# Gathers of the second relation and the pair pass with a bound, into buffers cleared by VectorE

## What was changed

The gathers of the compact table in the second relation and in the pair pass are given a bound of `NONE - 1` and pass over what lies beyond it. As nothing is then written to those rows of the buffer, VectorE clears half 0 of the four buffers at the start of either pass, and again each time that a group has been used; the gather waits for that count (`z_room`) instead of for the buffer's user. The other passes' gathers are as before.

```diff
+            if q["kind"] in ("R2", "P"):
+                c["z_room"].total += 4 + Q
...
-                def gather(name, dst, table, index, n):
+                def gather(name, dst, table, index, n, end=None):
+
+                    bound = {} if end is None else dict(bounds_check=end - 1, oob_is_err=False)
                     for k in range(G):
                         pool.indirect_dma_start(
                             out=dst(k), out_offset=None, in_=table,
-                            in_offset=bass.IndirectOffsetOnAxis(ap=index[:, n * G + k:n * G + k + 1], axis=0)
+                            in_offset=bass.IndirectOffsetOnAxis(ap=index[:, n * G + k:n * G + k + 1], axis=0), **bound
                         ).then_inc(rings[name][n % 4].sem, 16)
...
                 elif kind == "R2":
                     for n in range(Q):
-                        after("z_made", n - 3)
-                        gather("z_in", lambda k, n=n: Z[n % 4][:, 0, k, :], q["table"][:, :], csrcI, n)
+                        after("z_room", n + 1)
+                        gather("z_in", lambda k, n=n: Z[n % 4][:, 0, k, :], q["table"][:, :], csrcI, n, NONE)
...
                         if n < Q:
-                            after("s_made", n - 3)
-                            gather("z_in", lambda k, n=n: Z[n % 4][:, 0, k, :], q["table"][:, :], csrcI, n)
+                            after("z_room", n + 1)
+                            gather("z_in", lambda k, n=n: Z[n % 4][:, 0, k, :], q["table"][:, :], csrcI, n, NONE)
...
                 elif kind == "R2":
+                    for r in range(4):
+                        sig(vec.memset(Z[r][:, 0, :, :], 0.0), "z_room")
+
...
                             lift(now, bank[1], ht[now.r % 2], b1, room)
+
+                            sig(vec.memset(Z[now.r][:, 0, :, :], 0.0), "z_room")
...
                 elif kind == "P":
+                    for r in range(4):
+                        sig(vec.memset(Z[r][:, 0, :, :], 0.0), "z_room")
+
...
                         if e:
                             mark(e, "expanded")
+                        if now:
+
+                            after("s_made", now.n + 1)
+                            sig(vec.memset(Z[now.r][:, 0, :, :], 0.0), "z_room")
```

More of the change, by code:

```diff
@@ L256, in build @@
                  "fix_moved", "hs_moved", "n_squared", "n_rooted", "n_eased2"],
-            dve=["csrc_made", "u_taken", "picked", "marked", "leaky", "leaky2", "leaky3", "d_biased", "weighed",
+            dve=["z_room", "u_taken", "picked", "marked", "leaky", "leaky2", "leaky3", "d_biased", "weighed",
                  "halved", "quartered", "reduced", "msg_made", "s_made", "sq_summed", "sq_summed2", "inverted",
@@ L278, in build @@
             "rank": ["counted"],
-            "R1": ["turned", "moved", "csrc_made", "u_taken", *rel],
+            "R1": ["turned", "moved", "z_room", "u_taken", *rel],
             "R2": ["more_turned", "more_moved", "z_made", "eased", "leaky", "d_made", "d_biased", *rel],
@@ L722, in _ @@
                         after("turned", n - 3)
-                        after("csrc_made", n - 3)
+                        after("z_room", n - 3)
                         gather("z_in", lambda k, n=n: XR[n % 4][:, k, :], XC[0:N, :], srcI, n)
@@ L1164, in do @@
                             arrived("z_in", now)
-                            sig(vec.tensor_copy(csrcI[:, cols(now)], XR[now.r][:, :, D]), "csrc_made")
+                            sig(vec.tensor_copy(csrcI[:, cols(now)], XR[now.r][:, :, D]), "z_room")
                     steps(dve, 2, do)
                 elif kind == "R2":
+                    for r in range(4):
+                        sig(vec.memset(Z[r][:, 0, :, :], 0.0), "z_room")
                     def do(g, after=after, sig=sig, free=free, weigh=weigh, tree=tree, pick=pick, lift=lift):
```

## The program it belongs to

```python
def _rel_graph_conv(h, src, dst, etype, basis, coeff, loop_w, bias):
    W = jnp.einsum('rb,bio->rio', coeff, basis)
    XW = jnp.einsum('ni,rio->rno', h, W)
    m = XW[etype, src]
    agg = jax.ops.segment_sum(m, dst, num_segments=h.shape[0])
    return agg + h @ loop_w + bias
...
h = _rel_graph_conv(x, src, dst, ...1)          # the first relation
h = leaky_relu(h)
h = _rel_graph_conv(h, src, dst, ...2)          # the second relation
x = _layernorm(x + h)
# the pair layer
p1 = jnp.tanh(x @ pp_W + pp_b)
pair = jnp.concatenate([p1[src], p1[dst]], axis=-1)
h = ((pair @ pi_W1 + pi_b1) @ pi_W2).reshape(-1, H, 8)
i2 = jnp.tanh(jnp.einsum('ecb,eb->ec', h, edge_attr_8) @ ii_W + ii_b)
x = _layernorm(x + x.at[src].add(i2))
# then three message layers, each a segment_sum over dst, a norm, and a third relation
```

## Where the time went without the edit

| what | value |
|---|---|
| measured time | 8375.12 us |
| the profiled execution's own time | 8364.76 us |
| its span | 8363.1 us |
| busy in the span: PE, DVE, POOL, ACT | 5867.7, 4759.4, 5459.9, 2469.0 us |
| software DMA queue | 208480 packets, 148.00 MB, 18.1% of 16 engines |
| second relation's first and last gather | about 1941 and 2937 us |
| pair pass | about 3000 to 4345 us |

### Profiler output for the unedited kernel

The page is one execution under the profiler, slowest core; times in us unless marked ns, Lnnn a source line. Parts: engine busy times, 40 slices in busy tenths (PEclk is TensorE's granted clock), DMA queues, the critical chain, the costliest instruction groups (busy, mean ns, idle before and its releaser), DMA issues. The chain is left out here.

```text
span 8363.1 us, 128408 instructions
## 1 busy us (share of the span) xinstructions
PE 5867.7 (70%) x31522; PEld 3980.9 (48%) x31522; DVE 4759.4 (57%) x9305; ACT 2469.0 (30%) x5342; POOL 5459.9 (65%) x5169
## 2 busy tenths in 40 slices
PE   0476003886777778888867777877997997899644
PEld 0254002665555544333435555556776665555433
DVE  3656752663444446666657777763442333999544
ACT  0244000111111135555535555442221222222232
POOL 0477777776777758888877666635564554555477
PEclk9999555667888879999988889888998998999655
DMA  3254221333444445555545655547776776655343
GB/s 154 70 170 157 63 63 29 76 75 69 89 92 90 90 87 110 104 110 104 110 92 159 155 152 158 152 121 151 186 188 131 176 177 138 149 145 144 101 126 106
DMA packets 793262, 1006.92 MB, mean 120 GB/s; under 512 B 210755, under 2 KB 422851, under 8 KB 792863
## 3 DMA queue, kind: packets, MB, share of 16 engines
q1 hardware_dynamic: 577322, 829.04, 30.9%
q0 software_dynamic: 208480, 148.00, 18.1%
q10 hardware_dynamic: 7316, 28.33, 0.8%
HBM read 640.09 MB, written 364.69 MB: 120 GB/s over the span
## 5 line engine op out<-in xcount | busy, mean ns | idle before, releaser
L715 POOL DMA_INDIRECT Z<-A,mapI x1960 | 1951.7, 996 | 1040.9 <-PE bank L1838 513.0
L745 POOL DMA_INDIRECT A<-sums,tgtI x392 | 644.1, 1643 | 151.7 <-issue 117.9
L689 POOL DMA_INDIRECT big<-pay,hI x392 | 378.2, 965 | 421.0 <-DVEq L893 291.1
L1838 PEld LDWEIGHTS bank<-ident,Z 128*128 128x128 f32 x3136 | 488.7, 223 | 236.7 <-issue 236.7
L715 POOL DMA_INDIRECT Z<-A,srcI x392 | 430.5, 1098 | 246.7 <-DVE sR L1255 146.2
L1012 DVE TENSOR_TENSOR aux<-wide,coef 128x512 f32<-128x512 f32 x392 | 252.2, 685 | 515.8 <-PE wide L1816 515.8
L1885 PE MATMUL bank<-ident,big 128*64 128x128 f32 x784 | 104.2, 416 | 615.6 <-DMA big<-XC,srcI 613.5
L697 POOL DMA_INDIRECT XC<-slotF,mapI x392 | 424.9, 1084 | 141.8 <-issue 127.6
L715 POOL DMA_INDIRECT Z<-A,slotF x392 | 407.4, 1039 | 119.4 <-issue 119.4
L1838 PE MATMUL bank<-ident,Z 128*128 128x128 f32 x3136 | 482.8, 305 | 0.0
L1836 PE MATMUL bank<-cin,wna 128*128 128x512 f32 x588 | 348.9, 677 | 183.8 <-DMA Z<-A,mapI 63.4
(11 more groups left out here) (360 smaller groups left out, 14870.8 us busy)
## 6 DMA issues: line engine op xcount, KB each, us to landing
rows<-lrow SPq DMA_DIRECT2D x392, 256.0 KB
A<-sums SPq DMA_DIRECT2D x588, 128.0 KB
Z<-A SPq DMA_DIRECT2D x588, 128.0 KB, 3.8
Z<-A,mapI POOLq DMA_INDIRECT x1960
XC<-big SPq DMA_DIRECT2D x97, 260.0 KB
A<-coef ACTq DMA_DIRECT2D x1, 25088.0 KB
X1s<-hout SPq DMA_DIRECT2D x98, 256.0 KB
rows<-srow SPq DMA_DIRECT2D x98, 256.0 KB
```

The costliest lines, as they stand in the source:

```text
L689: pool.indirect_dma_start(out=pg[:, t, :, :].rearrange("p e f -> p (e f)"), out_offset=None, in_=pay[:, :], in_offset=bass.IndirectOffsetO ...
L715: pool.indirect_dma_start(out=dst(k), out_offset=None, in_=table, in_offset=bass.IndirectOffsetOnAxis(ap=index[:, n * G + k:n * G + k + 1] ...
L745: pool.indirect_dma_start(out=A3[:, :], out_offset=bass.IndirectOffsetOnAxis(ap=tgtI[:, m * G + k:m * G + k + 1], axis=0), in_=sums[m % 4] ...
L1838: ins = te.matmul(col(ps, k), col(Z[g.r].rearrange("p h k d -> p (h k d)"), k), ident[:, :], start=False, stop=k == G - 1)
```

## Expected

The prediction took GpSimd's issue of indirect DMAs to bound both changed passes. With the clears in idle time and no gain from fewer rows, 0.02 us on each of 784 gathers added 16 us: 8390 us, range 8280 to 8560 us.

## Measured

The kernel needs nearly the same time, 0.47% more.

The changed kernel took 8422.05 us (median of 8 runs, 8408.73 to 8438.73) against 8379.5 us of the kernel before: a ratio of 1.0047, 95% interval 1.0029 to 1.0064. Measured once more beside the experiments it was 8432.26 us against 8405.02 us, 1.0033 (1.0020 to 1.0046). It is slower by 27 to 43 us. The kernel before differs from session to session (8376 to 8405 us in the median), so each ratio is taken against its own session.

A forecast was written before the change was run, and what follows sets the result against it.

The forecast's parts named there:

- GpSimd sets the pace: Second relation and pair pass: GpSimd's indirect DMA issues set the pace, 10.18 us and 13.47 us a group; nothing moves off it.
- Fewer rows do not shorten an issue: Bounded gathers: issue is what costs; a DMA over 98 partitions took 955 ns, no less than one over 128.
- The price of the bound: The 784 gathers of both passes: unknown cost of a bound on each, taken as 0.02 us, 16 us.
- The other side that the prediction named: Comparing and skipping lengthens each of 784 issues by 0.25 us: 196 us, 8570 us; slower given 0.38.
- The clears fall into idle time: VectorE, both passes: 200 memsets of about 0.25 us, 50 us, fall into its idle time.
- the microsecond allowed for: Starts of the two passes: about a microsecond each.
- Fewer bytes give nothing: Both passes: some two thirds of rows passed over, DMA engines read less, but no gain counted in 8390 us.
- the way to a gain: Pair pass: if transfers stretch issues, fewer rows relieve 0.15 us on each of 784, 118 us, about 8260 us; faster given 0.2.
- The sum: Whole kernel: the price of a bound per gather times 784, 16 us, giving 8390 us.

## Afterwards

### Why the prediction was right, and which term it mis-sized

Predicted were 8390 us, in a range of 8280 to 8560 us, and no change beyond 0.5% as the likeliest; measured were 8422.05 us against 8379.5 us, 0.47% slower by the ratio and 0.51% by the medians, at the edge of that.

**The main cause.** A bound makes a gather's issue on GpSimd longer, 1.00 us instead of 0.945 us in the median of the second relation, and GpSimd sets the pace of both passes. With the bound alone, set so that no row is passed over, and nothing cleared, the kernel was 0.68% slower by the ratio and 0.76% by the medians (8468.91 us against 8405.02 us). With the clears alone it was unchanged (8402.85 us). With the bound on all eight gathers of a group in the second relation instead of four, that pass took 1029.2 us, against 1014.3 us with four and 995.9 us with none.

**GpSimd sets the pace.** Right. In the second relation it issues, before and after, without a pause but for 0.30 us between two instructions, and the pass grew by 20.7 us, which is the growth of its busy time there (758.21 us to 778.94 us). In the pair pass it waits besides for 34 us of 1344 us before, and for 28 us of 1356 us after.

**Fewer rows do not shorten an issue.** Right, though the rows that the prediction named do not show it: by them a gather over 98 partitions took 0.955 us and a usual one 0.996 us in the mean. That mean is raised by stretched gathers; the median in the second relation is 0.945 us. The bounded gathers of the second relation took 1.002 us in the median with 64% of the rows passed over and with none. The Trainium skill's page "DMA: Bandwidth & Descriptors", section "SWDGE vs HWDGE vs iDMA", says that a DMA issued from GpSimd has its descriptors computed by code on one of its cores. The trace agrees in so far as the time is spent in the instruction and not in the transfer, and it puts 0.057 us on the bound.

**The price of the bound.** Mis-sized: this is the term that failed. It was set at 0.02 us a gather, 16 us for 784. It measured 0.057 us (1.002 less 0.945), which is 45 us; with all eight gathers of a group bounded it was 0.052 us, 41 us for as many. The other side that the prediction named, 0.25 us for comparing and skipping, was over four times too large.

**The clears fall into idle time.** Right in the second relation, where the pass took 996.5 us with them and 995.9 us without. In the pair pass it holds for their own 0.27 us but not for what they shift: with the bound they lengthened it by 9 us (1347.4 us without clears, 1356.4 us with). Moved behind the additions by which VectorE sums an earlier group's products, into its wait for the gather, they cost nothing in the trace of the pass (1346.7 us). The times of the whole kernel, 1.0032 of the kernel before with the clear moved and 1.0033 to 1.0047 with it in place, do not tell the two apart. At the start of the pair pass GpSimd waited 2.81 us for the clears, where it had waited 2.18 us before: the microsecond allowed for was enough.

**Fewer bytes give nothing.** Wrong, and this hid the error above. The pair pass took 1383.3 us with a bound that passes nothing over and 1347.4 us with the one that passes 64% over, both without clears (the second leaves old values in the rows passed over). The prediction had named stretched issues in the pair pass as the way to a gain, but put them down to transfers in flight, and it took the 1.38 us of an average issue there, against 0.97 us, for a sign of them. Most of that difference is the kind of DMA: the gathers averaged 1.10 us, and the indirect DMAs that add results to a table 1.64 us, none under 1.55 us.

The stretched gathers are held by VectorE. Of the 392 of the pair pass before the change, the 89 that started with VectorE idle took at most 0.08 us above 0.945 us, whatever was in flight; the 85 that started under the first and longest of the additions that sum an earlier group's products were 37.4 us above in total, of 60.3 us for all. In the kernel with the bound alone, one that started 0.14 us into this addition of 1.22 us took 2.00 us and ended 0.92 us after the addition's end. A gather that starts under a VectorE instruction that reads PSUM is not held so: one begun 0.49 us into such an instruction of 1.21 us took 0.94 us. Rows that land about a microsecond sooner let VectorE's work begin sooner. With 64% of the rows passed over, as many gathers start under the addition (89 for 86), but nearer to its end, and are 28.0 us above 1.00 us in total, where they were 57.6 us with none passed over.

The Trainium skill's page "SBUF — State Buffer", section "SBUF: two separate sides", describes a pair of ports that VectorE and GpSimd share as an exclusive lock, taken by whichever starts first and held for the whole instruction: by VectorE in modes that use both of its ports, and with two inputs in SBUF, then only against a GpSimd instruction that reads SBUF. The gather reads its indices there. The trace agrees where VectorE starts first: 2.00 us for the gather above, and 1.04 us for one that starts when such an addition is nearly over. Where the gather starts first the trace does not show a lock for the whole instruction: an addition begun 0.45 us after a gather took 1.23 us, as one that meets none, and the gather 1.07 us. Comparisons with one tile as input hold a gather too: the 41 that started under one were 10.4 us above in total. A run that takes the additions away was not made, so that VectorE's instructions hold the gathers is read from the traces; what a run shows is that moving the clear alone makes the pair pass 10 us shorter.

**The sum.** The second relation lost 20.7 us and the pair pass 12.2 us in the trace, 32.9 us together, between the 27 and the 43 us of the two measurements. Without what the pair pass got back it would have been near the 57 to 64 us of the bound that passes nothing over. That the time came near to the forecast is in part luck: a price too small by 29 us and a gain put at nothing went opposite ways.

### What to carry to other kernels

Where the engine that issues indirect DMAs sets the pace, count the issues, not the bytes: passing over two thirds of the rows took 64% of the bytes away and still made each issue 6% longer. Before clearing a buffer to make skipping possible, see that the transfer itself is waited for. Small work on an engine with idle time is free only if it stands in the idle time; ahead of it, it shifts what follows against the other engine, and that alone was worth 10 us of a pass of 1350 us here, though it could not be told in the time of the whole kernel.

### What the runs showed of the hardware that was not expected

- Passing rows over makes packets smaller, not fewer: 25072 packets before and 25061 after in the second relation, at 25.73 MB and 17.49 MB. A packet of eight rows has 2048 bytes; with rows passed over the sizes are those of 256 bytes a row read and 4 bytes a row passed over, down to 32 bytes.
- A bound costs the same whether it passes over 64% of the rows or none: 992/1002/1041 ns in both. A register move of 29 ns comes with each.
- Unbounded gathers that alternate with bounded ones, four and four, have a median of 0.953 us, and 0.945 us among their own. The first two behind a change of kind are longer (0.957 us; bounded ones 1.006 us), the last two are not (0.944 and 0.997 us).
- In the pair pass a gather's issue took from 0.94 to 2.07 us, by when it started against VectorE's instructions. A gather begun under an addition of two on-chip tiles ended 0.81 to 0.91 us after the addition's end without a bound and 0.86 to 0.95 us with one, unless it had begun within the addition's first 0.05 us.
- The reverse was not seen: the 73 times that, in the changed kernel's pair pass, the first addition of the chain that sums an earlier group's products began more than 0.05 us behind the start of a gather and met no other, it took 1.22 to 1.23 us, as when it meets none, and the gather at most 0.08 us more than 1.00 us.
- With the clears and no bound the pass was 11 us shorter than the kernel before, and with the clears and the bound 9 us longer than with the same bound and no clears.
